# Attention over hyperedges: the product of weights and counts on GpSimd, denominators from a column of ones

## What was changed

GpSimd multiplies the exponentials by the counts, without a sum. h gets one column more, filled with ones, so column 128 of TensorE's product is the denominator, which VectorE reads from PSUM. VectorE takes the maximum three blocks ahead of the loop counter (one before) and adds one behind it (two before); ScalarE takes the exponential two blocks ahead (one before).

```diff
@@ norm_apply
+            if ones is not None:
+                link(nc.vector.memset(ones, 1.0))
@@ attend, vector
                 at_least(dve, maxed, c + 1)
+                at_least(dve, exped, c - 1)
                 nc.vector.tensor_scalar(ntop[b][:, :], top[b][:, :], -1.0, None, ALU.mult).then_inc(topped, 1)
-
-            def weigh(c, m, n):
-                b = m % 2
-                at_least(dve, exped, c + 1)
-                nc.vector.tensor_tensor_reduce(out=masked[m][:, :], in0=masked[m][:, :], in1=a_sb[m][0:R, 0:N], scale=1.0, scalar=0.0,
-                                               op0=ALU.mult, op1=ALU.add, accum_out=den[m][:, 0:1]).then_inc(weighted, 1)
 
             def add(c, m, n):
                 b, w = m % 2, c.value
-                at_least(dve, weighted, c + 1)
-                nc.vector.tensor_scalar(den[m][:, :], den[m][:, :], 1e-20, None, ALU.max).then_inc(bounded, 1)
+                at_least(dve, product, c + 1)
+                nc.vector.tensor_scalar(den[m][:, :], ps_o[b][0:R, D:D + 1], 1e-20, None, ALU.max).then_inc(bounded, 1)
...
-                at_least(dve, product, c + 1)
...
-            pipeline(dve, W, [(1, take_max), (0, weigh), (-2, add)])
+            pipeline(dve, W, [(3, take_max), (-1, add)])
+
+        @block.gpsimd
+        def _(pool):
+            def weigh(c, m, n):
+                at_least(pool, exped, c + 1)
+                nc.gpsimd.tensor_tensor(masked[m][:, :], masked[m][:, :], a_sb[m][0:R, 0:N], ALU.mult).then_inc(weighted, 1)
+            pipeline(pool, W, [(2, weigh)])
@@ attend, scalar
-            pipeline(act, W, [(1, exponent), (0, copy)])
+            pipeline(act, W, [(2, exponent), (0, copy)])
@@ attend, tensor
-                        ins = nc.tensor.matmul(ps_o[b][0:R, 0:D], wt_t[b][:, s, :], h[:, s, :], start=(s == 0), stop=(s == W - 1),
+                        ins = nc.tensor.matmul(ps_o[b][0:R, 0:D + 1], wt_t[b][:, s, :], h[:, s, :], start=(s == 0), stop=(s == W - 1),
@@ bass_graph_layers
-            h_sb = p.sb("h", [R, W, D])
+            h_sb = p.sb("h", [R, W, D + 1])
             norm_moments(nc, ctx, K, "l2_norm", K.x)
-            norm_apply(nc, ctx, K, "l2_apply", K.x, h_sb, relu=True)
+            norm_apply(nc, ctx, K, "l2_apply", K.x, h_sb[:, :, 0:D], relu=True, ones=h_sb[:, :, D:D + 1])
```

More of the change, by code:

```diff
@@ L1230, in _, with norm_apply @@
             nc.scalar.activation(root[:, :], deg[:, :], ACT.Sqrt).then_inc(rooted, 1)
-def norm_apply(nc, ctx, K, name, x, out, scale=None, offset=None, relu=False, add_to=None, gelu_first=False):
+def norm_apply(nc, ctx, K, name, x, out, scale=None, offset=None, relu=False, add_to=None, ones=None):
     with Part(nc, name, ctx) as p:
@@ L1600, in _ @@
                 part = prod[:, 0:n * D].rearrange("p (w d) -> p w d", d=D)
-                link(nc.vector.tensor_tensor(part, h[:, a:a + n, :], w_sb[0:R, :].unsqueeze(1).to_broadcast([R, n, D]), ALU.mult))
+                link(nc.vector.tensor_tensor(part, h[:, a:a + n, 0:D], w_sb[0:R, :].unsqueeze(1).to_broadcast([R, n, D]), ALU.mult))
                 link(nc.vector.tensor_reduce(s_col[:, a:a + n], part, AX.X, ALU.add))
```

## The computation

```python
h = relu(layernorm(x))
gathered = h[src]
scores = gathered @ W[0]                       # one score per node
seg_max = segment_max(scores, dst, 3125)
w = exp(scores - seg_max[dst])
denom = segment_sum(w, dst, 3125)
x = x + segment_sum((w / maximum(denom, 1e-20)[dst])[:, None] * gathered, dst, 3125)
```

## Baseline

| | |
|---|---|
| time, median of 3 runs | 4078.97 us (4077.5 to 4083.47) |
| profiled execution: its own time | 4085.75 us |
| profiled execution: span | 4084.0 us |
| PE / VectorE / ScalarE / GpSimd busy in the span | 3248.2 / 2530.2 / 1697.4 / 1378.8 us |

### Profiler output for the unedited kernel

How to read it: one execution, slowest core, us unless ns; L and a number is a source line. 1 busy time by engine, 2 the same in 40 slices (tenths; PEclk the granted TensorE clock), 3 DMA queues, 4 the chain that set the end, 5 groups by cost and what they waited for, 6 DMA issues and landing times. The chain is left out here.

```text
span 4084.0 us, 95883 instructions
## 1 busy us (share of the span) xinstructions
PE 3248.2 (80%) x24496; PEld 2884.2 (71%) x24496; DVE 2530.2 (62%) x7050; ACT 1697.4 (42%) x3622; POOL 1378.8 (34%) x1417
## 2 busy tenths in 40 slices
PE   1617688978883799999479999947999995299788
PEld 0405467855661599999359999944999994299566
DVE  4754444367785666666566666656666666697543
ACT  1414444044441355555225555522555552266000
POOL 0000000022221367667136766722677672000000
PEclk9555589989996899999789999978999997599889
DMA  0002266556661477777147777724777772221334
GB/s 26 1 4 104 95 218 214 169 174 221 222 229 49 145 214 215 214 213 215 48 132 215 214 214 213 215 65 121 214 214 214 214 214 69 71 87 55 134 131 155
DMA packets 380060, 627.88 MB, mean 154 GB/s; under 512 B 58352, under 2 KB 220635, under 8 KB 379863
## 3 DMA queue, kind: packets, MB, share of 16 engines
q1 hardware_dynamic: 311508, 419.28, 33.6%
q0 software_dynamic: 61280, 167.27, 13.2%
q10 hardware_dynamic: 7200, 40.50, 2.4%
HBM read 514.92 MB, written 111.93 MB: 153 GB/s over the span
## 5 line engine op out<-in xcount | busy, mean ns | idle before, releaser
L1394 POOL DMA_INDIRECT l_msg_got<-send_rows,l_msg_idx x1272 | 1219.4, 959 | 796.6 <-issue 523.3
L1489 PE MATMUL l_msg_ps<-l_w,l_msg_hid_t 128*128 128x128 f32 x4992 | 658.3, 274 | 0.0
L1529 ACT ACTIVATE l_msg_hid_t<-l_msg_ps 128x512 f32<-128x512 f32 x627 | 375.0, 598 | 646.0 <-PE l_msg_ps L1480 646.0
L1489 PEld LDWEIGHTS l_msg_ps<-l_w,l_msg_hid_t 128*128 128x128 f32 x4992 | 611.0, 191 | 0.0
L1474 PE MATMUL l_msg_ps<-l_msg_edge,l_we_h 128*128 128x256 f32 x2508 | 603.1, 303 | 0.0
L1422 DVE TENSOR_TENSOR l_msg_msg_b<-l_msg_ps,l_b 128x256 f32<-128x256 f32 x624 | 264.9, 424 | 331.8 <-PE l_msg_ps L1489 328.3
L1170 PE MATMUL l_spread_ps<-l_spread_parts,l_spread_at 125*125 125x384 bf16 x2500 | 433.0, 332 | 28.3 <-DMA l_spread_at<-a_cols 22.2
L1435 DVE TENSOR_TENSOR l_agg<-l_agg,l_msg_ps_a 125x256 f32 x627 | 263.9, 421 | 286.8 <-issue 286.8
L1474 PEld LDWEIGHTS l_msg_ps<-l_msg_edge,l_we_h 128*128 128x128 f32 x2508 | 429.9, 190 | 0.0
L1521 ACT CAST l_msg_near<-l_recv_hl 125x512 fp32r x630 | 390.9, 620 | 93.8 <-issue 40.1
L1468 PE MATMUL l_msg_ps<-ident,l_msg_got 128*128 128x128 f32 x2508 | 379.7, 274 | 48.0 <-DMA l_msg_got<-send_rows,l_msg_idx 48.0
(11 more groups left out here) (311 smaller groups left out, 5043.2 us busy)
## 6 DMA issues: line engine op xcount, KB each, us to landing
l_msg_edge<-edges SPq DMA_DIRECT2D x636, 256.0 KB
l_spread_at<-a_cols SPq DMA_DIRECT2D x75, 800.0 KB, 4.3
edges<-encode_both SPq DMA_DIRECT2D x114, 512.0 KB, 2.9
l_msg_rel_b<-rel_rows SPq DMA_DIRECT2D x636, 64.0 KB
encode_raw<-in_edge_attr SPq DMA_DIRECT2D x228, 128.0 KB, 2.2
l_msg_got<-send_rows,l_msg_idx POOLq DMA_INDIRECT x1272
a_cols<-l_spread_at ACTq DMA_DIRECT2D x25, 800.0 KB, 8.5
a_rows<-count_a_sb ACTq DMA_DIRECT2D x25, 782.0 KB, 3.3
```

The lines of the kernel that those rows point to most:

```text
L1394: pool.indirect_dma_start(got[m][:, h, :], None, p_dram, bass.IndirectOffsetOnAxis(ap=idx[m][:, h:h + 1], axis=0)).then_inc(gathered[m], 16)
L1489: ins = nc.tensor.matmul(ps2[q][:, h, 0:D], hid_t[q][:, c, h * 128:(h + 1) * 128], M.w2[:, c, :], start=(c == 0), stop=(c == 1))
L1529: nc.scalar.activation(hid_t[q][:, :, :], ps1[q][:, :, :], ACT.Relu).then_inc(relu1, 1)
```

## On the chip

New time over old: 1.0132, so slower.

The changed kernel takes 4134.9 us (median of 4 runs, 4131.31 to 4137.84) against 4080.91 us for the kernel before on the same chips: a ratio of 1.0132, 95% interval 1.0115 to 1.015. It is 54 us slower.

The account below looks back on a forecast made before the run. The prediction took GpSimd and VectorE taking turns in the attention stage as the bound: about 11.5 us a block, 2.4 us more over some 21 blocks, 4079 + 50 = 4129 us, range 4068 to 4158.

Parts of the forecast that it names:

- The direction and the cause: Attention stage: GpSimd's multiply and VectorE's maximum and membership test take turns, so the kernel is slower; chance of slower 0.66.
- GpSimd's price: Attention stage, GpSimd's two-input multiply of 3125 elements: bounded at 4.5 to 9.1 us, taken as 7 us.
- The pace: Attention stage, time per block when GpSimd and VectorE take turns: 7 + 3.42 + 0.97 + small gaps, about 11.5 us.
- the small gaps: Attention stage, added to the multiply, maximum and membership test within about 11.5 us a block; no size given separately.
- The fill: Start of the attention pipeline: a longer fill takes back about 3 us of the 14 us gained if engines ran freely.
- the slower case: Attention stage: GpSimd and VectorE take turns, 2.4 us more a block, kernel 4129 us; chance of slower 0.66.
- The sum: Attention stage: 2.4 us more a block over some 21 blocks is 50 us, and 4079 + 50 = 4129.
- The other side: Attention stage: GpSimd and VectorE overlap freely, GpSimd under 8.4 us, TensorE sets the pace, kernel 4068 us; faster 0.22.
- The 8.45 us: Attention stage, TensorE's own work per block: the 9.08 us period less its 0.63 us wait for the multiply.

## Afterwards

### Why the prediction came out right, and where its terms were off

**The direction and the cause.** The forecast was that GpSimd's multiply and VectorE's maximum and membership test would take turns rather than overlap, and that the kernel would be slower. That is the main cause of the measured 54 us (4080.9 to 4134.9 us). In the changed kernel the maximum takes 3.42 us when it meets no GpSimd multiply and 8.94 to 9.25 us in the steady part when it begins under one. With the maximum alone made a reduction with one SBUF input, of the same 3.41 us, the kernel took 4066.9 us; with the multiply alone put back on VectorE it took 4080.5 us, as before the change; with GpSimd writing ones instead of multiplying, reading one column only, 4071.5 us in a single run. The Trainium skill, SBUF — State Buffer, Who interferes with whom, states that a VectorE instruction with two SBUF inputs contends with a GpSimd one that reads SBUF and not with one that only writes, and that the later one blocks fully. These runs agree: the maximum took 8.95 us when it began under a GpSimd multiply, ending 3.28 us after it, and 3.42 us under GpSimd's writes. Left open is whether the maximum's output of 125x3125 plays a part, which the reduction drops together with the second input.

**GpSimd's price.** Bounded at 4.5 to 9.1 us from a small one-input operation and taken as 7 us; it measures 6.11 to 6.13 us undisturbed, 1.96 ns per element. By the Trainium skill, GPSIMD Engine Reference, section 3.1, which gives about 2.6 cycles per element at 1.2 GHz for two inputs, the estimate would be 6.8 us; the measurement is a tenth below it, with a second input in bf16.

**The pace.** Forecast 11.5 us a block, measured 10.9 us. The multiply was put 0.9 us too high; the small gaps, put at 0.1 us, are 0.4 us. The turns alone account for 10.5 us.

**The fill, the step that failed.** The prediction put no more than about 3 us on a longer start of the pipeline, and left it out of the sum for the slower case. It is 14.2 us. The first block's result is added 46.5 us after the first membership test (3534.26 to 3580.8), before the change 32.3 us after it. Three rows of the changed kernel's start show why:

```profile
3543.65 6.68 DVE L1616 TENSOR_SCALAR attend_member<-attend_a 125x3125 bf16<-125x3125 bf16 x1
...
3559.78 2.90 ACT L1650 ACTIVATE attend_masked<-attend_masked,attend_ntop 125x3125 f32<-125x3125 f32 x1 [13.11 <-DVE attend_ntop L1624]
...
3563.20 3.17 PE L1674 MATMUL attend_ps_t<-ident,attend_masked 125*125 125x125 f32 x13 [9.92 <-ACT attend_wt_t L1658]
```

The third block's membership test and maximum are each held by a multiply. ScalarE, in order, has the third exponential ahead of the first block's copies, so it idles 13.1 us and TensorE 9.9 us behind it. The lead itself costs less: with the multiply back on VectorE the same distance was 37.1 us, 4.8 us more than before, and the stretch from the first added block to the last was 204.7 us, 5.7 us less than before. So the lead in the main moves work of later blocks into the start; the 9.4 us above 37.1 are GpSimd's. With the one-input maximum the distance was 33.9 us, so about 3 us was a fair price for free overlap.

**The sum.** Forecast 2.4 us x 21 = 50 us with no fill. Measured: 14.2 us of fill, and 37.7 us from the first added block to the last (210.4 us before, 248.1 after), 51.9 together; the rest of the kernel was 2.5 us shorter in the second trace, and the two spans differ by 49.4. The slower pace was overrated by 12 us and a fill of 14 us was missing, and the two nearly cancelled. That the total of 4129 us came so close is luck; its terms were worse.

**The other side.** Free overlap was priced at 4068 us with TensorE at 8.45 us a block. With the one-input maximum the kernel took 4066.9 us and TensorE, at 129 columns, 8.26 us a block (two results in a row are added at 3640.86 and 3649.12). The 8.45 us, the period of before less TensorE's idle time of 0.63 us, were 0.2 us too high, because a wait costs TensorE more than its idle time: the four transposes behind it take 0.69 us instead of 0.60, and the last two products before it run out alone (0.39 us), where without a wait the next transposes start 0.22 us after them.

### What to carry to other kernels

Before giving GpSimd a share of VectorE's work, count the SBUF inputs on both sides. Here, where both read two, and also where VectorE ran a bf16 operation at 3.2 elements per ns, their times added, and a longer instruction moved to GpSimd made the sum larger: 6.1 + 3.4 + 1.0 us against 9.1 us a block with VectorE alone. The remedy was to change what VectorE reads: a one-input maximum over all scores (the counts of non-members are zero, so it changes only what is subtracted, though scores far below the maximum may then underflow) turned 54 us of loss into 14 us of gain. In a pipeline with an in-order engine in the middle, work out the first blocks one by one: a stage put ahead delays the first block's later stages.

### What the runs showed of the hardware that was not expected

- The wait of one of the two engines for the other is not shown as idle time. It is in the duration of the instruction that waits: 9.0 instead of 3.4 us on VectorE, 8.4 instead of 6.1 us on GpSimd. VectorE's 43.64 busy us in a window of 50 hid it; only the mean against the kernel before, or minimum against maximum of one group, shows it.
- GpSimd's writes leave the two-input maximum alone (3.42 us under 2.70 us writes) but hold the membership test, bf16 in and out at 3.2 elements per ns: up to 6.04 us instead of 0.97. The one-input reduction was not held by the multiply, which reads and writes.
- Even a GpSimd read of 125x1 waits for the whole of VectorE's instruction (2.67 us, where the shortest of the 25 took 0.19).
- After 5.0 us without work, and after 3.07 us as well, TensorE's next four transposes took 1.20 us instead of 0.60, and the clock granted from 3650 to 3700 us was 0.87, a mixture of its two levels, 1.2 and 2.4 GHz. Before the change, with waits of 0.5 to 0.8 us a block, it was 1.00 in the same stretch.
